# Two steps of a cross-attention kernel put in another order: SyncE's block writes ahead of its loads and store, and VectorE's turn of cn behind the result

## The chip, the cores and the metric

The kernel runs on one core of one Trainium2 chip. The metric is the device time of one execution in microseconds (us). Its engines here are TensorE (PE, matrix products and transposes), VectorE (DVE), ScalarE (ACT), GpSimd (POOL) and SyncE (SP), which only issues DMAs. Each engine works through its own instructions in the order in which they were written, and semaphores tie them together.

## What is computed

For each of 64 batch entries: text x (128 x 256) attends to two sources of 128 x 128, ctx and fside, each with its own layer norms and weights. Both results are added to x, then comes a layer norm and a dense layer with a residual.

```python
def _cma(x1, x2, ln1_g, ln1_b, ln2_g, ln2_b, Wq, bq, Wk, bk, Wv, bv, Wo, bo):
    x1n = _ln(x1, ln1_g, ln1_b)
    x2n = _ln(x2, ln2_g, ln2_b)
    q = x1n @ Wq + bq
    k = x2n @ Wk + bk
    v = x2n @ Wv + bv
    attn = jax.nn.softmax(jnp.einsum('bqe,bke->bqk', q, k) * scale, axis=-1)
    ctx = jnp.einsum('bqk,bke->bqe', attn, v)
    return ctx @ Wo + bo
out_a = _cma(text, audio, ...)     # audio = ctx, 64 x 128 x 128
out_v = _cma(text, video, ...)     # video = fside
output = out_a + out_v + text
residual = output
output = _ln(output, ln_g, ln_b) @ fc_W + fc_b
return output + residual
```

Everything is float32.

## The kernel before

**Pairs and periods.** The batch is worked through in 32 pairs of entries (PAIRS = 32). All engines run the same loop over periods t (run_periods): in period t each engine does its steps for several pairs at once, each step at its own distance from t. The order of the steps in a period is written out by hand in each engine's period(t). A step reaches another engine through a semaphore that counts pairs.

**The products.** Wq and Wk are multiplied together ahead of the loop, as are Wv and Wo, so per pair there remain: u = xn times the joined matrix (L953 to L958), the scores u times cn turned (L898), ac = attn times cn (L938), y (L968 to L973), and the dense layer f (L867 to L880). u, y and f are made of a high and a low part: ScalarE copies the high part out of PSUM (xT_hi, acT_hi, yT_hi), VectorE subtracts it to get the low part (xT_lo L731, acT_lo L614, yT_lo L609).

**cn turned.** cn is the normalised ctx and fside of a pair, made by GpSimd (normalise_c, L358). The scores need it transposed. For the first two pairs TensorE transposes it (TURNED_ON_PE = 2). From pair 2 on it goes another way: VectorE turns it in blocks of 32 x 32 (turn_c, L631, into turned), SyncE writes the blocks to scratch in DRAM (write_blocks, L268, one DMA of 256 KB) and reads them back at their final places (read_blocks, L275, four DMAs of 64 KB, into mixed). Both turned, scratch and mixed have two buffers. The waits in these steps:

```python
sp.wait_ge(turned_ready, p + 1 - TURNED_ON_PE)        # write_blocks(p)
sp.wait_ge(mixed_in[p % 2], mixes(p - 2))             # write_blocks(p), from pair 4 on
sp.wait_ge(written, 16 * (p + 1 - TURNED_ON_PE))      # read_blocks(p)
wait_pairs(sp, s_done, p - 1)                         # read_blocks(p)
dve.wait_ge(cn_ready, p + 1)                          # turn_c(p)
wait_pairs(dve, written, 16 * (p - 1 - TURNED_ON_PE)) # turn_c(p)
```

**SyncE's period t** reads the blocks of pair t + 1, loads pair t + 6 (x, ctx, fside: L259 to L261), stores the result of pair t - 4 (L286, which waits for VectorE's out_ready) and writes the blocks of pair t + 2.

**VectorE's period t** adds the result of pair t - 4 (L650), makes yT_lo of pair t - 3 and xT_lo of pair t + 1, takes the maxima of the scores (L604), the statistics of x (L637) and of ctx and fside (L642) of pair t + 4, acT_lo of pair t - 1, then turns cn of pair t + 2, inverts the sums of the softmax (L620), and adds y with its statistics (L664, L673).

**GpSimd's period t** makes the five small steps of the norms' scales for pair t + 3 (power, L343, is the long one), cn of pair t + 3, and attn of pair t (L366), which waits for VectorE's inv_sum. TensorE's scores of pair t (L898) wait for mixed_in; the last of its steps in a period are the transposes of yn, then those of attn (L829) and of xn (L912) open the next.

Of the kernel before, what the change touches and what calls it, by code (L numbers as in the profile page):

```python
# [42 lines left out]
TURNED_ON_PE = 2  # L43


def xattn_kernel(nc, x, ctx_in, fside, w_q, w_kv, w_o, fc_w, vector_cols, bias_rows, out):
# [4 lines left out]
    PAIRS = B // 2  # L51
# [15 lines left out]
    with es:  # L67
# [125 lines left out]
        def is_pair(p):  # L193

            return 0 <= p < PAIRS

        def wait_pairs(eng, semaphore, count):

            if count > 0:
                eng.wait_ge(semaphore, count)  # L200

        def run_periods(period, behind, ahead, before={}):

            for t in range(-ahead, PAIRS + behind):
                before.get(t, lambda: None)()
                period(t)
# [5 lines left out]
        def mixes(p):  # L212

            return 64 * ((p - TURNED_ON_PE) // 2 + 1)
# [17 lines left out]
        def is_last(p):  # L232
            return p == PAIRS - 1
# [14 lines left out]
        @block.sync  # L248
        def _(sp):
            sp.dma_start(cols[:, :], vector_cols).then_inc(cols_in, 16)  # L250
            for a in range(2):
                sp.dma_start(wq[:, a, :, :], w_q[a].rearrange("(k p) e -> p k e", p=P)).then_inc(wq_in[a], 16)

            def load(p):

                wait_pairs(sp, cn_ready, p - RING + 1)
                wait_pairs(sp, y_ready, p - X_RING + 1)
                arrived = loaded[p % X_RING]
                sp.dma_start(x_ring[:, p % X_RING], x_pairs[p]).then_inc(arrived, 16)  # L259
                sp.dma_start(raw[:, p % RING, 0], c_pairs[p]).then_inc(arrived, 16)  # L260
                sp.dma_start(raw[:, p % RING, 1], f_pairs[p]).then_inc(arrived, 16)  # L261

            def write_blocks(p):

                sp.wait_ge(turned_ready, p + 1 - TURNED_ON_PE)
                if p - 2 >= TURNED_ON_PE:
                    sp.wait_ge(mixed_in[p % 2], mixes(p - 2))
                sp.dma_start(scratch[p % 2], turned[:, p % 2].rearrange("p j m c -> p j (m c)")).then_inc(written, 16)  # L268

            def read_blocks(p):  # L270

                sp.wait_ge(written, 16 * (p + 1 - TURNED_ON_PE))
                wait_pairs(sp, s_done, p - 1)
                for j in range(4):
                    sp.dma_start(mixed[32 * j:32 * j + 32, p % 2].rearrange("p i m c -> p i (m c)"),  # L275
                                 scratch[p % 2, :, j, :].rearrange("(i p) n -> p i n", i=4)).then_inc(mixed_in[p % 2], 16)

            def store(p):
                w = p % 2
                if is_last(p):  # L280
                    for b, ready in enumerate((out_first_ready, out_ready)):
                        sp.wait_ge(ready, 1 if b == 0 else PAIRS)
                        sp.dma_start(out[2 * PAIRS - 2 + b], result[:, w, b, :]).then_inc(stored[w], 16)
                else:
                    sp.wait_ge(out_ready, p + 1)
                    sp.dma_start(out_pairs[p], result[:, w, :, :]).then_inc(stored[w], 16)  # L286

            def period(t):
                if TURNED_ON_PE <= t + 1 < PAIRS:
                    read_blocks(t + 1)  # L290
                if is_pair(t + 6):
                    load(t + 6)
                if is_pair(t - 4):
                    store(t - 4)
                if TURNED_ON_PE <= t + 2 < PAIRS:
                    write_blocks(t + 2)

            def load_wkv():
                for i in range(2):
                    sp.dma_start(wkv[:, :, i, :], w_kv[:, i].rearrange("a p e -> p a e")).then_inc(wkv_in[i], 16)  # L300

            def load_wo():
                sp.dma_start(rows[:, :, :], bias_rows).then_inc(rows_in, 16)
                sp.dma_start(wo[:, :, :, :], w_o.rearrange("a (k p) d -> p a k d", p=P)).then_inc(wo_in, 16)

            def load_wf():
                sp.dma_start(wf[:, :, :], fc_w.rearrange("(k p) d -> p k d", p=P)).then_inc(wf_in, 16)

            run_periods(period, 4, 6, before={-5: load_wkv, -4: load_wo, -3: load_wf})
            for s in range(2):  # L310
                sp.wait_ge(stored[s], 16 * (PAIRS // 2 + s))
# [226 lines left out]
        def _(dve):  # L538
# [89 lines left out]
            def turn_c(p):  # L628
                dve.wait_ge(cn_ready, p + 1)
                wait_pairs(dve, written, 16 * (p - 1 - TURNED_ON_PE))  # L630
                dve.transpose(turned[:, p % 2].rearrange("p j m c -> p m j c"),  # L631
                              cn[:, p % CN_RING].rearrange("p a b (j c) -> p (a b) j c", c=32)).then_inc(turned_ready, 1)
# [13 lines left out]
            def add_result(p):  # L646
                w = p % 2
                dve.wait_ge(f_done, p + 1)
                wait_pairs(dve, stored[w], 8 * (p - w))
                dve.tensor_tensor(flat(result[:, w]), f_bank(p, 0)[:, :], flat(y[:, p % RING]), ALU.add).then_inc(out_ready, 1)  # L650
# [40 lines left out]
            def period(t):  # L691
                w, v = t % 2, (t + 1) % 2
                if t == PAIRS - 1:
                    find_maxima(t, w)
                    y_stats(t - 2)
                    add_result(t - 4)
                    invert_sums(t, w)
                    normalise_last_attn(w)
                    ac_low(t, v)
                    yn_low(t, v)  # L700
                    add_y(t - 1)
                    return
                if t == PAIRS:
                    ac_low(t, v)
                    add_last_y(t - 1)
                    aggregate_last_y()
                    yn_low(t, v)
                    add_result(t - 4)
                    return
                if t == PAIRS + 1:  # L710
                    yn_low(t, v)
                    r = y_chain(t - 2) % RING
                    dve.wait_ge(norm_ready, y_chain(t - 2) + 1)
                    dve.tensor_scalar(yn[:, w, 1, :], y[:, (t - 2) % RING, 1, :], rstd[:, r, 7:8], offset[:, r, 7:8],
                                      ALU.mult, ALU.add).then_inc(yn_second_ready, 1)
                    add_result(t - 4)
                    yn_low(t + 1, w)
                    return
                if t == PAIRS + 2:
                    add_result(t - 4)  # L720
                    return
                if t == PAIRS + 3:
                    add_last_result(t - 4)
                    return
                if is_pair(t - 4):
                    add_result(t - 4)
                if is_pair(t - 3):
                    yn_low(t, v)
                if is_pair(t + 1):
                    dve.wait_ge(xhi_ready, t + 1 + 1)  # L730
                    dve.tensor_tensor(flat(xT_lo[v]), bank_xT[:, :], flat(xT_hi[v]).bitcast(FP32),  # L731
                                      ALU.subtract).then_inc(xlo_ready, 1)
                if t == -1:
                    make_m_lo()
                if t == 1:
                    make_f_lo()
                if is_pair(t):
                    find_maxima(t, w)
                if t == 1:
                    make_o_lo()  # L740
                if t <= -3:
                    x_stats(t + 4)
                    raw_stats(t + 4)
                if t == -1:
                    x_stats(2)
                    raw_stats(2)
                if t >= -1 and is_pair(t + 4):
                    x_stats(t + 4)
                if is_pair(t - 1):
                    ac_low(t, v)  # L750
                if t >= -1 and is_pair(t + 4):
                    raw_stats(t + 4)
                if TURNED_ON_PE <= t + 2 < PAIRS and t >= 1:
                    turn_c(t + 2)
                if is_pair(t):
                    invert_sums(t, w)
                if t == 0:
                    turn_c(t + 2)
                if is_pair(t - 1):
                    add_y(t - 1)  # L760
# [230 lines left out]
def flat(ap):  # L991

    ap = ap[:]
    names = " ".join("abcdef"[:len(ap.shape) - 1])
    return ap.rearrange(f"p {names} -> p ({names})") if len(ap.shape) > 2 else ap
# [34 lines left out]
```

## Time and profile before

| | |
|---|---|
| median of 3 runs | 268.33 us (265.13 to 268.88) |
| the profiled execution's own time | 267.8 us |
| its span in the trace | 266.0 us |
| busy: TensorE, VectorE, ScalarE, GpSimd | 95%, 82%, 76%, 65% |
| granted TensorE clock | 1.0 over the whole span |
| SyncE's longest wait | for scratch to be written, 84.8 us in 30 waits |

The span is what the trace covers of one execution; its time is 1.8 us more. All positions below are microseconds from the start of the span. The three runs of this kernel differ by 3.75 us, the profiled one lies between them.

### The profile page before, as it was taken

Reading aid. Unit: us, or ns where it says so; the run is one execution under the profiler, and the core shown is the slowest. Engines: PE = TensorE matmul, PEld = TensorE weight load, DVE = VectorE, ACT = ScalarE, POOL = GpSimd, SP = SyncE. Lnnn points to the kernel's source line nnn. Section 1 sums busy time; section 2 is a strip of 40 time slices with the busy share of each in tenths; the row PEclk is TensorE's granted clock in tenths of the full one; section 3 lists DMA queues with packets and bytes.
Section 4 is the critical chain, followed back from the end, with each engine's and each line's share of the span. In section 5 each row is a group of like instructions: output and inputs, shape, how many; then the busy total and the mean of one; then the engine's idle time right before and its main releaser. Section 6 shows DMA issues by size and latency. Waiting matters only on the chain.

```text
span 266.0 us, 6739 instructions
## 1 busy us (share of the span) xinstructions
PE 252.8 (95%) x2134; PEld 245.9 (92%) x2134; DVE 219.5 (82%) x415; ACT 200.9 (76%) x566; POOL 173.4 (65%) x359
## 2 busy tenths in 40 slices
PE   6799979999999999999898999999999999999995
PEld 6687879999999999899898999999999999999884
DVE  3587878989888888888787898888888899776784
ACT  3667877898888888769687678877888777896741
POOL 1689996776777667657666566677666766733340
PEclk9999999999999999999999999999999999999999
DMA  5974545435556654455663555666555564332104
GB/s 175 334 222 144 160 135 158 152 122 177 184 188 198 193 163 145 141 185 169 197 199 102 161 169 186 189 193 197 191 155 173 172 210 131 123 123 79 43 0 158
DMA packets 58501, 43.19 MB, mean 162 GB/s; under 512 B 4705, under 2 KB 54625, under 8 KB 58466
## 3 DMA queue, kind: packets, MB, share of 16 engines
q1 hardware_dynamic: 58466, 42.77, 51.8%
q8 instruction: 17, 0.28, 0.5%
q14 instruction: 18, 0.15, 0.2%
HBM read 26.49 MB, written 16.25 MB: 161 GB/s over the span
## 4 chain that ended last, share of the span: by engine, by line
PE 61%; DMA 14%; SPq 11%; POOL 5%; DVE 4%; issue 2%; ACT 1%; DVEq 0%; POOLq 0%
DMA scratch<-turned 11%; PE bank_s L898 8%; PE bank_ac L938 7%; SPq L275 5%; PE bank_u L953 4%; PE bank_u L958 4%; PE bank_y L973 4%; PE bank_u L954 4%; PE bank_y L968 4%; PE bank_y L969 4%; PE bank_pT L829 3%; PE bank_f L880 3%; PE bank_f L868 3%; PE bank_f L867 3%; PE bank_xT L912 3%; PE bank_ac L850 3%
## 5 line engine op out<-in xcount | busy, mean ns | idle before, releaser
L366 POOL TENSOR_TENSOR attn<-exps,inv_sum 128x512 f32<-128x512 f32 x31 | 32.3, 1041 | 40.6 <-DVE inv_sum L620 40.6
L358 POOL TENSOR_SCALAR cn<-raw,rstd,offset 128x128 f32<-128x128 f32 x128 | 56.0, 452 | 3.2
L343 POOL TENSOR_TENSOR power<-var_eps,minus_half 128x8 f32<-128x8 f32 (+2 forms) x37 | 54.3, 1466 | 2.9
L466 ACT ACTIVATE exps<-bank_s,neg_max 128x128 f32<-128x128 f32 x128 | 45.0, 371 | 1.0 <-DVE neg_max L604 1.0
L431 ACT ACTIVATE yT_hi<-bank_ac 128x512 fp32r<-128x512 f32 x28 | 16.7, 597 | 32.0 <-PE bank_ac L850 32.0
L453 ACT ACTIVATE xn<-x_ring,offset,rstd 128x256 f32<-128x256 f32 x64 | 35.1, 606 | 3.3 <-POOL offset L349 3.3
L480 ACT ACTIVATE yn<-y,offset,rstd 128x256 f32<-128x256 f32 x63 | 35.1, 622 | 2.3 <-POOL offset L349 2.3
L953 PE MATMUL bank_u<-xT_hi,m_hi 128*128 128x256 f32 x128 | 35.8, 302 | 0.0
L898 PE MATMUL bank_s<-mixed,uT 128*128 128x128 f32 x240 | 32.6, 279 | 3.3 <-DMA mixed<-scratch 3.3
L938 PE MATMUL bank_ac<-attnT,cn 128*128 128x128 f32 x256 | 34.0, 276 | 0.4 <-ACT attnT L441 0.4
L898 PEld LDWEIGHTS bank_s<-mixed,uT 128*128 128x128 f32 x240 | 29.1, 191 | 4.7 <-DMA mixed<-scratch 4.4
L954 PE MATMUL bank_u<-xT_hi,m_lo 128*128 128x256 f32 x128 | 33.1, 280 | 0.0
L731 DVE TENSOR_TENSOR xT_lo<-bank_xT,xT_hi 128x512 fp32r<-128x512 f32 x32 | 22.1, 691 | 12.9 <-ACT xT_hi L436 12.8
L968 PE MATMUL bank_y<-o_hi,acT_hi 128*128 128x256 f32 x126 | 32.5, 281 | 0.2 <-ACT acT_hi L460 0.2
L969 PE MATMUL bank_y<-o_lo,acT_hi 128*128 128x256 f32 x126 | 32.2, 279 | 0.0
L938 PEld LDWEIGHTS bank_ac<-attnT,cn 128*128 128x128 f32 x256 | 31.1, 192 | 0.6 <-ACT attnT L441 0.6
L867 PE MATMUL bank_f<-f_hi,yT_hi 128*128 128x256 f32 x120 | 30.6, 279 | 0.0
L868 PE MATMUL bank_f<-f_lo,yT_hi 128*128 128x256 f32 x120 | 30.4, 278 | 0.0
L609 DVE TENSOR_TENSOR yT_lo<-bank_ac,yT_hi 128x512 fp32r<-128x512 f32 x28 | 19.4, 691 | 10.3 <-ACT yT_hi L431 10.1
L460 ACT ACTIVATE acT_hi<-bank_ac 128x512 fp32r<-128x512 f32 x32 | 19.1, 598 | 11.5 <-PE bank_ac L938 9.4
L466 ACT ACTIVATION_READ_ACCUMULATOR exps<-bank_s,neg_max 128x1 f32 x128 | 27.2, 212 | 0.0
L341 POOL TENSOR_TENSOR var_eps<-stats,counts_eps 128x8 f32<-128x8 f32 (+2 forms) x36 | 7.2, 201 | 28.4 <-DVE stats L673 21.1
(154 smaller groups left out, 708.7 us busy)
## 6 DMA issues: line engine op xcount, KB each, us to landing
x_ring<-in_x SPq DMA_DIRECT2D x32, 256.0 KB, 2.8
out<-result SPq DMA_DIRECT2D x31, 256.0 KB, 3.3
scratch<-turned SPq DMA_DIRECT2D x30, 256.0 KB, 3.3
mixed<-scratch SPq DMA_DIRECT2D x120, 64.0 KB, 2.0
raw<-in_ctx SPq DMA_DIRECT2D x32, 128.0 KB, 2.8
raw<-in_fside SPq DMA_DIRECT2D x32, 128.0 KB, 3.2
wq<-in_Wq SPq DMA_DIRECT2D x2, 256.0 KB, 2.9
wkv<-in_Wkv SPq DMA_DIRECT2D x2, 256.0 KB, 4.9
```

The source lines that it names most:

```text
L343: pool.tensor_tensor(power[:, w, cols], var_eps[:, w, cols], minus_half[:, cols], ALU.pow).then_inc(power_done, 1)
L358: last = pool.tensor_scalar(cn[:, p % CN_RING, a, b, :], raw[:, r, a, b, :], rstd[:, r, i:i + 1], offset[:, r, i:i + 1], ALU.mult, ALU.add)
L453: last = act.activation(xn[:, w, b, :], x_ring[:, (t + 2) % X_RING, b, :], ACT.Identity, bias=offset[:, r, b:b + 1], scale=rstd[:, r, b:b ...
L466: last = act.activation(exps[:, w, i, :], bank_s[:, i * P:(i + 1) * P], ACT.Exp, bias=neg_max[:, w, i:i + 1], accum_out=exp_sum[:, w, i:i ...
L867: pe.matmul(o, yT_hi[slot][:, k, b, :], f_hi[:, k, :], start=(k == 0), stop=False)
L868: pe.matmul(o, yT_hi[slot][:, k, b, :], f_lo[:, k, :], start=False, stop=False)
L898: last = pe.matmul(bank_s[:, at:at + P], uT[:, slot, a, b, :], cT_ab, start=True, stop=True)
L938: last = pe.matmul(bank_ac[:, i * P:(i + 1) * P], cn[:, (t - 1) % CN_RING, i // 2, i % 2, :], attnT[:, v, i, :], start=True, stop=True)
L953: pe.matmul(u, m_hi[:, a, k, :], xT_hi[v][:, k, :], start=(k == 0), stop=False)
L954: pe.matmul(u, m_lo[:, a, k, :], xT_hi[v][:, k, :], start=False, stop=False)
L968: pe.matmul(o, acT_hi[v][:, 2 * a + b, :], o_hi[:, a, :], start=(a == 0), stop=False)
L969: pe.matmul(o, acT_hi[v][:, 2 * a + b, :], o_lo[:, a, :], start=False, stop=False)
```

## The change

On SyncE, write_blocks(t + 2) stands directly behind read_blocks(t + 1), ahead of load(t + 6) and store(t - 4), in every period. On VectorE, turn_c(t + 2) stands directly behind add_result(t - 4) in periods 3 to 29; in periods 0, 1 and 2 it stays where it was. Nothing is added or left out.

```diff
             def period(t):
                 if TURNED_ON_PE <= t + 1 < PAIRS:
                     read_blocks(t + 1)
+                if TURNED_ON_PE <= t + 2 < PAIRS:
+                    write_blocks(t + 2)
                 if is_pair(t + 6):
                     load(t + 6)
                 if is_pair(t - 4):
                     store(t - 4)
-                if TURNED_ON_PE <= t + 2 < PAIRS:
-                    write_blocks(t + 2)
...
                 if is_pair(t - 4):
                     add_result(t - 4)
+                if 3 <= t < PAIRS - 2:
+                    turn_c(t + 2)
                 if is_pair(t - 3):
                     yn_low(t, v)
...
-                if TURNED_ON_PE <= t + 2 < PAIRS and t >= 1:
+                if 1 <= t < 3:
                     turn_c(t + 2)
```

SyncE's queue in a period in the middle of the program, before, with the semaphores that each row waits for:

```order
L275 DMA mixed<-scratch 32x4x128 [waits s_done,written]
L275 DMA mixed<-scratch 32x4x128 x3
L259 DMA x_ring<-in_x 128x2x256 [waits y_ready,cn_ready]
L260 DMA raw<-in_ctx 128x2x128
L261 DMA raw<-in_fside 128x2x128
L286 DMA out_0<-result 128x2x256 [waits out_ready]
L268 DMA scratch<-turned 128x512 [waits mixed_in0,turned_ready]
```

The same period of the changed kernel:

```order
L275 DMA mixed<-scratch 32x4x128 [waits s_done,written]
L275 DMA mixed<-scratch 32x4x128 x3
L268 DMA scratch<-turned 128x512 [waits mixed_in0,turned_ready]
L259 DMA x_ring<-in_x 128x2x256 [waits y_ready,cn_ready]
L260 DMA raw<-in_ctx 128x2x128
L261 DMA raw<-in_fside 128x2x128
L286 DMA out_0<-result 128x2x256 [waits out_ready]
```

The write to scratch moved from behind the store to ahead of the loads; between it and the next period's first read, which waits for it (written), there now stand four DMAs, where there were none.

VectorE's queue in a period in the middle, before (result is pair t - 4, turned pair t + 2):

```order
L650 TENSOR_TENSOR result<-bank_f,y 128x512 [waits stored1,f_done]
L609 TENSOR_TENSOR yT_lo<-bank_ac,yT_hi 128x512 [waits yhi_ready]
L731 TENSOR_TENSOR xT_lo<-bank_xT,xT_hi 128x512 [waits xhi_ready]
L604 TENSOR_REDUCE neg_max<-bank_s 128x4 [waits exp_ready,s_done]
L637 BN_STATS stats<-x_ring 128x6 [waits norm_ready,loaded3]
L614 TENSOR_TENSOR acT_lo<-bank_ac,acT_hi 128x512 [waits achi_ready]
L642 BN_STATS stats<-raw 128x6 x2
L631 STREAM_TRANSPOSE turned<-cn 128x4x4x32 [waits written,cn_ready]
L620 RECIPROCAL inv_sum<-exp_sum 128x4 [waits attn_ready,exp_ready]
L664 TENSOR_TENSOR y<-bank_y,x_ring 128x512 [waits y_done]
L673 BN_STATS stats<-y 128x6 [waits norm_ready,y_ready]
```

The same period of the changed kernel:

```order
L650 TENSOR_TENSOR result<-bank_f,y 128x512 [waits stored1,f_done]
L631 STREAM_TRANSPOSE turned<-cn 128x4x4x32 [waits written,cn_ready]
L609 TENSOR_TENSOR yT_lo<-bank_ac,yT_hi 128x512 [waits yhi_ready]
L733 TENSOR_TENSOR xT_lo<-bank_xT,xT_hi 128x512 [waits xhi_ready]
L604 TENSOR_REDUCE neg_max<-bank_s 128x4 [waits exp_ready,s_done]
L637 BN_STATS stats<-x_ring 128x6 [waits norm_ready,loaded3]
L614 TENSOR_TENSOR acT_lo<-bank_ac,acT_hi 128x512 [waits achi_ready]
L642 BN_STATS stats<-raw 128x6 x2
L620 RECIPROCAL inv_sum<-exp_sum 128x4 [waits attn_ready,exp_ready]
```

The transpose of cn moved over six rows, from ahead of inv_sum to ahead of yT_lo and xT_lo. (L733 is the L731 of before.)

## Rows read from the trace of the kernel before

**Rows 1.** The page: the span, and busy time of each engine.
```profile
span 266.0 us, 6739 instructions
PE 252.8 (95%) x2134; PEld 245.9 (92%) x2134; DVE 219.5 (82%) x415; ACT 200.9 (76%) x566; POOL 173.4 (65%) x359
```

**Rows 2.** Busy us by engine in four stretches of 9, 9, 6, 3 periods.
```profile
38.91:104.32 65.41, 65.41 (x578) 65.41 (x577) 58.41 (x107) 53.72 (x153) 46.83 (x91) 1.00 0.54 168
104.32:174.80 70.48, 67.17 (x578) 65.94 (x577) 60.16 (x109) 53.97 (x154) 47.05 (x91) 1.00 0.56 170
174.80:218.83 44.03, 44.03 (x387) 43.90 (x385) 39.54 (x73) 35.99 (x103) 31.32 (x61) 1.00 0.59 184
218.83:240.68 21.85, 21.85 (x194) 21.85 (x193) 17.58 (x31) 17.99 (x52) 12.90 (x27) 1.00 0.38 126
```

**Rows 3.** The waits: total us, times, longest us.
```profile
PEld bank_s L898 <- DMA mixed<-scratch: 4.4, 5, 1.3
PE bank_s L898 <- DMA mixed<-scratch: 3.3, 4, 1.1
SPq L275 <- DMA scratch<-turned: 84.8, 30, 4.2
SPq L286 <- DVE result L650: 20.4, 6, 8.8
```

**Rows 4.** The chain that ended last: start us, us, what.
```profile
83.14 0.89 PE bank_s L898 x8
...
89.12 0.70 DVE result L650
...
90.36 3.67 DMA scratch<-turned
...
127.15 1.99 DMA mixed<-scratch
129.19 1.16 PE bank_s L898 x8
```

**Rows 5.** SyncE's queue in order of time, and the writes' time to landing.
```profile
120.52 2.01 SPq L286 DMA_DIRECT2D out<-result  x1
122.62 0.41 SPq L268 DMA_DIRECT2D scratch<-turned  x1
125.84 1.75 SPq L275 DMA_DIRECT2D mixed<-scratch  x4
127.68 0.39 SPq L259 DMA_DIRECT2D x_ring<-in_x  x1
...
129.71 0.41 SPq L268 DMA_DIRECT2D scratch<-turned  x1
...
DMA to landing us min/median/max: 2.0/3.3/4.9
```

**Rows 6.** One steady period in order of time: start us, us, engine.
```profile
63.19 1.73 POOL L358 TENSOR_SCALAR cn<-raw,rstd,offset 128x128 f32<-128x128 f32 x4
67.34 0.69 DVE L650 TENSOR_TENSOR result<-bank_f,y 128x512 f32<-128x512 f32 x1
67.87 1.64 POOL L343 TENSOR_TENSOR power<-var_eps,minus_half 128x8 f32<-128x8 f32 x1
68.41 0.69 DVE L609 TENSOR_TENSOR yT_lo<-bank_ac,yT_hi 128x512 fp32r<-128x512 f32 x1 [0.37 <-ACT yT_hi L431]
69.39 0.69 DVE L731 TENSOR_TENSOR xT_lo<-bank_xT,xT_hi 128x512 fp32r<-128x512 f32 x1 [0.28 <-ACT xT_hi L436]
70.72 0.39 PE L958 MATMUL bank_u<-xT_lo,m_hi 128*128 128x256 f32 x2
72.49 0.69 DVE L631 STREAM_TRANSPOSE turned<-cn 128x512 f32<-128x512 f32 x1
```

**Rows 7.** The same view early on, where GpSimd and turned overlap.
```profile
21.65 1.04 POOL L366 TENSOR_TENSOR attn<-exps,inv_sum 128x512 f32<-128x512 f32 x1
21.72 0.71 DVE L631 STREAM_TRANSPOSE turned<-cn 128x512 f32<-128x512 f32 x1 [0.20 <-POOL cn L358]
```

## The prediction

> **What bounds the kernel now.** I read the page first: TensorE is busy for 95% of the span at full granted clock, and the nearest other engine, VectorE, for 82% [rows 1]. So in steady state the time is TensorE's own work, and a change that only reorders VectorE and SyncE can give back no more than what TensorE loses by waiting. The question is how much that is, and where.
>
> The span cut at the starts of the transposes of xn (one per period) answers it [rows 2]. Nine periods from 38.91 take 65.41 us, 7.27 us each, and TensorE is busy in all of them. The next nine, from 104.32, take 70.48 us, and TensorE is busy for 67.17 of them. Then six take 44.03 us (7.34 each), and three take 21.85 us (7.28 each).
>
> The list of waits names the cause [rows 3]. The scores wait for the DMA that brings mixed in: 4.4 us in five waits (the weight loads' row; the matmuls' row, 3.3 us, is the same waits seen a little later and isn't added). SyncE's own queue waits 84.8 us in 30 waits for scratch to be written, 2.8 us in each period, and only 20.4 us, six times, for the result. The chain of waits confirms that SyncE is the one that is late [rows 4]: up to 83.14 it runs through TensorE, from 89.12 to 129.19 through SyncE's issues and the writes of scratch alone, and it comes back to TensorE when mixed lands at 129.19.
>
> One turn of SyncE shows why [rows 5]. From the write at 122.62 it sits still until the data has landed, 3.22 us. Then four reads of the blocks take it 1.75 us, three loads and the store together 2.03 us (127.68 to 129.71), and the next write is issued at 129.71: 7.09 us for the turn. The write's time to land is 2.0 to 4.9 us with a median of 3.3 [rows 5]. With the median the turn is 7.2 us, just the period of TensorE; with 4.9 it is 8.8 us, 1.5 us more. TensorE and SyncE are thus tied, with hardly a reserve, and each slow write (or an issue that sticks, such as the 2.01 us of a store) reaches the scores.
>
> **SyncE's new order.** write_blocks(t + 2) moves ahead of the three loads and the store; read_blocks(t + 2) still opens the next period. The landing of the write is now waited for while SyncE issues 2.03 us of loads and store. The turn becomes reads 1.75 + 0.09, then the larger of the landing and of (write 0.47 + 2.03 = 2.5 us): 5.1 us at the median landing, 6.7 us at the longest, both under 7.27. So SyncE can no longer fall behind by its own work. The landing itself is not dearer than before, since the write stands ahead of the loads' and the store's 768 KB rather than behind them; if it were as slow as the longest row, the sum doesn't change. The number of DMAs and their bytes are the same.
>
> SyncE will instead wait for turned_ready, and the loads and the store are queued behind that wait. Who waits for those: store(t - 4) frees a result buffer for VectorE two periods (14.5 us) later, and load(t + 6) is read first by the statistics four pairs ahead, two periods later. A shift of 1 or 2 us costs nothing in either. In periods 0 to 2 turned is still made late, so there load(6) to load(8) go behind that wait; the same two periods cover them. Cost taken: nothing; if the cover were gone, the longest of the early shifts (one turn of loads, 2.0 us) would be paid once.
>
> **The cn turned in front, on VectorE.** Without this move the write at SyncE's front would wait for a transpose that ends 5.8 us into the period (result at 67.34, turned at 72.49 plus 0.69) [rows 6]. With it, turned ends 1.4 us after the result starts (68.03 + 0.69 = 68.72). Its input is there: cn of the same pair comes from GpSimd's period before, 63.19 to 64.92 in this frame, over 3 us earlier. Then by the order of the rows, with full durations and no overlap: yT_lo would start at 68.72 instead of 68.41 (it waited 0.37 for ScalarE before), and xT_lo at 69.41 instead of 69.39 (it waited 0.28). So 0.69 us of work goes into 0.65 us of waiting, and xT_lo is late by 0.02. TensorE takes xT_lo from 70.72 on, 0.64 us after it ended; it is not touched. Later steps of VectorE's period are 0.6 us earlier; inv_sum then frees GpSimd's attn earlier, which TensorE wasn't waiting for. Cost taken: nothing, with a reserve of 0.6 us per period. If a step were late beyond that reserve, each 0.1 us would cost 27 times, 2.7 us.
>
> The new reserve of mixed, from one period start P (the result's start): write at P + 1.5, landed by P + 4.8 at the median and P + 6.4 at the longest, four reads issued 1.75 us, landed another 2.0 us later (the read at 127.15) [rows 4]: P + 8.6 to P + 10.2. The scores of that pair run two periods after those that start at P + 1.3 (83.14 + 7.27 = 90.41, against the result at 89.12): P + 15.8. There are 5.6 us in hand where now there are none, so that single outliers of 1.4 us no longer show.
>
> **A rule against this place of turned.** At its new place turned starts (68.03) while GpSimd computes power (67.87, for 1.64 us) [rows 6]. A row shows that pairing is harmless: turned at 21.72 started 0.07 us after GpSimd's attn (21.65, 1.04 us) and took 0.71 us, 0.02 over its usual 0.69, and attn took its usual 1.04 [rows 7]. By that row nothing is added.
> The Trainium skill, State Buffer page ("SBUF — State Buffer", section "SBUF: two separate sides"), says that a VectorE operation in a two-port mode shares an exclusively locked port pair with GpSimd, and that the later one blocks for the whole instruction. By that rule, if turned counted as such an operation, it would be held until power ends; the trace's one pairing does not show it, so the rule doesn't enter the sum.
>
> **The sum.** The first nine periods have no loss, and 65.41 us is what nine cost. Second stretch: 70.48 - 65.41 = 5.07 us back. Third: six periods at 7.27 are 43.6, so 0.42 us over; reads landed just in time there and cost a part of it, but TensorE was busy throughout, so I take half, 0.2. The last three periods have 0.05 over, taken as nothing. The start and the tail after 240.68 are unchanged. Together 5.3 us. The profiled execution took 267.8 us (span 266.0), so 267.8 - 5.3 = 262.5 us. Bounds: only the waits themselves come back (4.4 us): 263.4; everything above 7.27 a period comes back (5.5 us): 262.3. One profiled execution stands 0.5 us from the median of the timed runs, so the forecast's own range gets 0.5 below the lower bound: 261.8 to 263.4. The profiled time is 0.5 under the median of the three runs (268.33); these span 265.13 to 268.88, as luck with slow writes would give, and without the tie the new kernel should be steadier. I take 262.5 as its time in timed runs too.
>
> **Rivals.**
> - Only part comes back: something else is late in a few periods once mixed isn't (an x_ring load behind the write, an issue that sticks before a store, xT_lo in periods with a late ScalarE). For it: of the 5.5 us, TensorE's own busy time holds some that no wait explains. Against it: in 38.91 to 104.32 nothing else was late. About half comes back: 263.4 to 265.8, 12%.
> - The change doesn't do what it says: mixed stays late because the reads, now behind 768 KB of loads and store, land later, or the write does. The turn would exceed 7.27 us only with a landing over 5.4 us, above every write seen, and even then the 5.6 us in hand have to be used up first. 266 to 269, 7%.
> - Slower: turned is held by GpSimd's power until 69.51. Then turned ends at 70.20, yT_lo at 70.89, xT_lo at 71.58, while TensorE wants it at 70.72: 0.86 us late in each of the 27 periods from 3 on, 23 us, so about 286 us. It starts to cost when turned is held for over 0.6 us. Against it stands the row of 21.72. 3%; milder forms of it that end near 262 are in the forecast. This is the result that the State Buffer page of the Trainium skill would give if its rule applied here.
> - More comes back than I sum, under 261.8: 4%.
>
> **How the numbers follow.** The forecast, 261.8 to 263.4, has 74%. The range must leave out no more than 2 in 10: with the partial case nearly whole it goes from 261.7 to 265.6. A measurement of this kernel tells about 2% from no change, which is 262.96 us against 268.33. My forecast lies just beyond it: of the 74% I put some 53 below 262.96, with the 4 of the lowest case 57%. Slower by over 2% is 3%, the rest, 40%, is within 2%.
>
> **What the changed profile would show.** Right: waits of the scores for mixed gone or under 0.5 us; the nine periods from the tenth on take 65.4 to 66 us instead of 70.48; SyncE waits for turned in most periods, and for scratch about 1 us instead of 2.8; the chain of waits runs through TensorE from period 3 to the tail; idle before yT_lo and xT_lo on VectorE nearly zero. Wrong: a wait of TensorE's u for xT_lo, turned longer than 0.7 us or held before power's end, writes that land after more than 5.4 us, or a new wait of the statistics for a load.

## The result and the profile after

The changed kernel takes 265.49 us (median of 17 runs, 265.06 to 267.32), against 268.5 us before in the same runs (265.13 to 272.54). Between the medians it is 3.0 us (1.1%). The ratio is 0.9931 with a 95% interval of 0.9903 to 0.9958: about 0.7% faster, a gain clear of noise but under 2%. It is smaller than the difference of the medians because it leaves out runs over 1.5% above a kernel's fastest one, and that drops six of the 17 runs of the kernel before, which spreads by 7.4 us, and none of the changed one. The profiled execution took 265.49 us with a span of 263.7, so 2.3 us less than the 267.8 of before. I had forecast 5.3 us less, and 262.5 us. The time lies just inside the outer range (261.7 to 265.6) and outside the forecast proper (261.8 to 263.4): less than half of the gain came in that execution, and about half between the medians.

The part of the forecast that concerns SyncE came true. The page, first lines: TensorE is busy longer than before [rows 1], in a shorter span.

```profile
span 263.7 us, 6739 instructions
PE 254.1 (96%) x2134; PEld 247.7 (94%) x2134; DVE 218.5 (83%) x415; ACT 201.0 (76%) x566; POOL 173.5 (66%) x359
```

SyncE's list of waits (total us, times, longest) has turned over. It waits for turned instead of for scratch [rows 3], and TensorE's list has no line for mixed any more.

```profile
SPq L268 <- DVE turned L631: 74.2, 29, 4.0
SPq L286 <- DVE result L650: 22.4, 5, 8.7
SPq L275 <- DMA scratch<-turned: 5.2, 5, 1.2
```

The write of scratch also lands sooner from its new place, where no loads or store were issued just ahead of it: 2.1 us at the median and 2.9 at most, against 3.3 and 4.9 [rows 5]. The first line is the changed kernel's, the second that of the experiment below that has VectorE's half alone and so SyncE's old order:

```profile
DMA to landing us min/median/max: 2.0/2.1/2.9
DMA to landing us min/median/max: 2.3/3.3/5.5
```

It goes with the place in SyncE's queue: every version below with SyncE's new order has 2.1 us at the median, wherever VectorE's turn stands.

The same four stretches as in [rows 2], of 9, 9, 6 and 3 periods, answer where the other half went:

```profile
38.83:105.31 66.48, 66.48 (x579) 66.26 (x578) 58.24 (x108) 53.75 (x153) 46.84 (x91) 1.00 0.61 183
105.31:171.89 66.58, 66.58 (x578) 66.33 (x577) 59.34 (x110) 53.99 (x154) 47.06 (x91) 1.00 0.59 179
171.89:216.21 44.32, 44.32 (x386) 44.15 (x385) 39.53 (x74) 36.00 (x103) 31.33 (x61) 1.00 0.55 167
216.21:238.39 22.18, 22.18 (x195) 22.09 (x194) 17.37 (x31) 18.00 (x52) 12.90 (x27) 1.00 0.34 109
```

The second stretch went from 70.48 to 66.58, 3.9 us less. But the first, where nothing had been lost, went from 65.41 to 66.48, 1.1 us more, and the last two went from 65.88 to 66.50 together. Every period now costs 7.39 us on average, though the engine is busy and no line of the waits names a reason. (The loss of about 0.1 us at a time is hidden in the overlap of instructions. Even the weight loads, busy for 66.26 of 66.48 us, show only 0.22 us of the 1.07.)

The chain that ended last, start and duration, shows which step grew in every period but the first of the 27: the eight matmuls of ac (L940, the L938 of before) take 1.00 us instead of 0.89. The scores just ahead of them keep their 0.89.

```profile
60.28 0.44 PE bank_ac L852 x4
60.72 0.44 PE bank_pT L831 x4
61.15 0.44 PE bank_xT L914 x4
61.59 0.89 PE bank_s L900 x8
62.48 1.00 PE bank_ac L940 x8
```

The instructions in order of time say why. VectorE and TensorE's weight loads in one steady period of the changed kernel:

```profile
67.77 0.69 DVE L650 TENSOR_TENSOR result<-bank_f,y 128x512 f32<-128x512 f32 x1
68.38 0.70 DVE L631 STREAM_TRANSPOSE turned<-cn 128x512 f32<-128x512 f32 x1
69.00 0.65 DVE L609 TENSOR_TENSOR yT_lo<-bank_ac,yT_hi 128x512 fp32r<-128x512 f32 x1
69.81 0.69 DVE L733 TENSOR_TENSOR xT_lo<-bank_xT,xT_hi 128x512 fp32r<-128x512 f32 x1 [0.16 <-ACT xT_hi L436]
...
69.77 0.97 PEld L940 LDWEIGHTS bank_ac<-attnT,cn 128*128 128x128 f32 x8
```

And the first weight load of ac before, in the period of [rows 6]:

```profile
69.24 0.97 PEld L938 LDWEIGHTS bank_ac<-attnT,cn 128*128 128x128 f32 x8
```

Before, yT_lo started at 68.41 and ended at 69.10 [rows 6]; ac's first weights were loaded at 69.24, 0.14 us later. Now yT_lo ends at 69.65, and the weights are loaded at 69.77, 0.12 us later. The gap is 0.11 to 0.12 us in nearly every period, and also in the two versions below in which ac waits as here (VectorE's half alone, and the spare turn), so for this wait it is the least that the wait leaves between the two. (It isn't one for all waits: where y waits for acT_lo, the least gap is 0.05 us, as two experiments below show.) So ac had 0.02 us in hand, not a reserve. The wait is in the code: yn's transposes go to bank_ac, which ac overwrites, so ac waits for ylo_ready, that is, for VectorE to have read them.

### The profile page after: what moved, and what is told of

It is laid out like the page before. It is cut to its first block, busy times and chain, and to the rows that moved or that the text cites. A ratio compares the mean times of both kernels' runs of the same rounds, so it can differ in the third digit from the quotient of the medians.

```text
span 263.7 us, 6739 instructions
## 1 busy us (share of the span) xinstructions
PE 254.1 (96%) x2134; PEld 247.7 (94%) x2134; DVE 218.5 (83%) x415; ACT 201.0 (76%) x566; POOL 173.5 (66%) x359
## 4 chain that ended last, share of the span: by engine, by line
PE 85%; SPq 4%; DVE 3%; POOL 3%; DMA 2%; ACT 1%; issue 1%; DVEq 0%; POOLq 0%
PE bank_ac L940 11%; PE bank_s L900 10%; PE bank_y L975 5%; PE bank_u L960 5%; PE bank_y L970 5%; PE bank_y L971 5%; PE bank_pT L831 5%; PE bank_u L955 5%; PE bank_u L956 5%; PE bank_f L882 5%; PE bank_f L870 5%; PE bank_f L869 5%; PE bank_xT L914 5%; PE bank_ac L852 4%; DMA raw<-in_fside 2%; POOL cn L358 1%
## 5 line engine op out<-in xcount | busy, mean ns | idle before, releaser
L664 DVE TENSOR_TENSOR y<-bank_y,x_ring 128x512 f32<-128x512 f32 x31 | 21.4, 691 | 17.9 <-PE bank_y L975 17.7
L940 PE MATMUL bank_ac<-attnT,cn 128*128 128x128 f32 x256 | 35.9, 283 | 0.4 <-ACT attnT L441 0.4
L940 PEld LDWEIGHTS bank_ac<-attnT,cn 128*128 128x128 f32 x256 | 31.0, 191 | 1.3 <-ACT attnT L441 0.6
L900 PE MATMUL bank_s<-mixed,uT 128*128 128x128 f32 x240 | 31.7, 275 | 0.0
L733 DVE TENSOR_TENSOR xT_lo<-bank_xT,xT_hi 128x512 fp32r<-128x512 f32 x32 | 22.1, 691 | 8.9 <-ACT xT_hi L436 8.8
```

The source lines that it names most:

```text
L900: last = pe.matmul(bank_s[:, at:at + P], uT[:, slot, a, b, :], cT_ab, start=True, stop=True)
L940: last = pe.matmul(bank_ac[:, i * P:(i + 1) * P], cn[:, (t - 1) % CN_RING, i // 2, i % 2, :], attnT[:, v, i, :], start=True, stop=True)
```

## The experiments

The theory after the result: turned in front makes yT_lo end 0.12 us later (1.88 us behind result's start instead of 1.76), TensorE's ac waits for that in each period, and this takes away 2.7 us or more. Rivals: the write of scratch, which is now issued just as ac starts, disturbs ac; the turn beside GpSimd's power costs; SyncE's half needs VectorE's half. All times are medians; the first four ran on one chip, the next four on another, the last three on a third. The kernel before gave 267.82, 270.88 and 267.18 us there, with single runs from 261.91 to 272.79. The compared versions keep within 2.3 us from run to run (VectorE's half alone within 4.7), so I compare them with each other. Some of these comparisons cross chips. Two versions were timed a second time: SyncE's half gave 262.37 us and, on another chip, 262.23, the changed kernel 265.49 (its chip is not on record) and 264.80. So a difference of up to 0.7 us between versions on different chips says nothing. Where it matters, I also give the time of the 27 periods in the trace.

### The turn behind yT_lo

```diff
-                if 3 <= t < PAIRS - 2:
-                    turn_c(t + 2)
                 if is_pair(t - 3):
                     yn_low(t, v)
+                if 3 <= t < PAIRS - 2:
+                    turn_c(t + 2)
```

> The changed kernel, with the turn of cn one step further back on VectorE: behind yT_lo instead of ahead of it (periods 3 to 29). Theory (yT_lo): the products ac (L940 of the changed kernel) wait for yT_lo, since yn's transposes and ac share a bank; in the kernel before yT_lo ended 0.14 us ahead of the first weight load of ac, so the turn in front of it makes ac about 0.1 us late in each of 27 periods, 2.7 us. Here yT_lo is back at its old time and xT_lo, which has 0.6 us in hand, is 0.4 us late: ac takes 0.89 us again instead of 1.00, periods of 7.26 instead of 7.36, 262.5 to 263.2 us. Rival (the DMA): the write of scratch, which now starts just as ac does, slows it by reading turned; it still starts within 0.6 us of that place, so 265 to 266 us. Rival (GpSimd): turned beside power costs; it is still beside it, 265 to 266 us.

Measured: 266.07 us (265.67 to 266.89), half a microsecond longer than the changed kernel's first result. As a forecast of the time this missed. The chain was as I said as far as ac, which took 0.89 us again, so the late yT_lo does explain ac, and neither a write nearby nor power beside the turn lengthened it. But now y's matmuls were late. VectorE, and the weight load of y's low product:

```profile
68.89 0.69 DVE L609 TENSOR_TENSOR yT_lo<-bank_ac,yT_hi 128x512 fp32r<-128x512 f32 x1 [0.37 <-ACT yT_hi L431]
69.50 0.70 DVE L631 STREAM_TRANSPOSE turned<-cn 128x512 f32<-128x512 f32 x1
70.12 0.65 DVE L733 TENSOR_TENSOR xT_lo<-bank_xT,xT_hi 128x512 fp32r<-128x512 f32 x1
71.91 0.67 DVE L614 TENSOR_TENSOR acT_lo<-bank_ac,acT_hi 128x512 fp32r<-128x512 f32 x1
...
72.38 0.19 PEld L971 LDWEIGHTS bank_y<-o_lo,acT_hi 128*128 128x128 f32 x1
72.63 0.30 PEld L975 LDWEIGHTS bank_y<-o_hi,acT_lo 128*128 128x128 f32 x2
```

The load at 72.63 should follow that at 72.38 after 0.12 us; it comes 0.13 late, 0.05 after acT_lo ended at 72.58. It is 0.05 us after acT_lo's end in each of the periods in which y waits like this. In SyncE's half alone the gap is 0.13 us, so acT_lo has 0.08 us in hand: a second step with next to no reserve. I had checked xT_lo's 0.64 us only, and not what queues behind it.

### SyncE's half alone

```diff
                 if TURNED_ON_PE <= t + 1 < PAIRS:
                     read_blocks(t + 1)
+                if TURNED_ON_PE <= t + 2 < PAIRS:
+                    write_blocks(t + 2)
                 if is_pair(t + 6):
                     load(t + 6)
                 if is_pair(t - 4):
                     store(t - 4)
-                if TURNED_ON_PE <= t + 2 < PAIRS:
-                    write_blocks(t + 2)
```

> Only SyncE's half of the change: write_blocks ahead of loads and store, the turn of cn where it was before (5.8 us into the period). Theory (yT_lo): SyncE's write then comes at 5.9 us into the period and lands by 9.2 to 10.8; reads land by 15 us at most, before the scores at 15.8; no wait for mixed and no late yT_lo: 262.5 to 263.2 us. Rival (the turn in front is needed): loads and store are queued behind the late turn, reads come just in time, a part of the waits for mixed stays: 264 to 267 us.

Measured: 262.37 us (261.91 to 262.89). That is the time that I had forecast for the whole change. Two stretches of its trace, the first of nine periods and the second of eighteen, show 7.26 us per period throughout; TensorE's weight loads have no gap either:

```profile
39.29:104.63 65.34, 65.34 (x579) 65.34 (x577) 58.37 (x107) 53.80 (x153) 47.06 (x91) 1.00 0.57 171
104.63:235.31 130.68, 130.68 (x1155) 130.68 (x1153) 116.03 (x211) 108.09 (x307) 91.74 (x177) 1.00 0.56 172
```

SyncE waits for the late turn, 82.5 us in 30 waits, and it harms nobody:

```profile
SPq L268 <- DVE turned L631: 82.5, 30, 3.9
SPq L275 <- DMA scratch<-turned: 4.5, 4, 1.2
```

So the turn in front was not needed for mixed to be in time.

### VectorE's half alone

SyncE's period as before, VectorE's as in the changed kernel.

```diff
                 if is_pair(t - 4):
                     add_result(t - 4)
+                if 3 <= t < PAIRS - 2:
+                    turn_c(t + 2)
...
-                if TURNED_ON_PE <= t + 2 < PAIRS and t >= 1:
+                if 1 <= t < 3:
                     turn_c(t + 2)
```

> Only VectorE's half of the change: the turn of cn behind the result, SyncE in the old order. Theory: SyncE's turn of 7.1 to 7.2 us at the usual landing stays, so the waits for mixed stay, though a period of 7.36 on TensorE leaves SyncE 0.1 us more each: 267 to 270 us, with ac at 1.00 us. Rival (the late turn was what made mixed late): 265 to 266 us, and no wait for mixed.

Measured: 267.46 us (266.03 to 270.72), against 267.82 for the kernel before in the same runs. The ratio says the opposite, 1.008 (1.0025 to 1.013), but it leaves out the longest 18 of the 29 runs of the kernel before, so I take neither sign as shown. The wait for mixed is there, but small, 1.2 us in two waits instead of 4.4 in five, for in this execution TensorE's periods are 7.35 to 7.45 us long and SyncE's turn of 7.2 keeps up:

```profile
PEld bank_s L900 <- DMA mixed<-scratch: 1.2, 2, 0.8
SPq L275 <- DMA scratch<-turned: 82.9, 30, 5.1
```

The halves thus don't add up: VectorE's half costs about what the waits for mixed had cost, and hides most of them (in one trace; other runs of this version were up to 3.9 us longer). On its own it is about no change; on top of SyncE's half it costs 2.6 us on one chip, and 3.1 between the first results.

### A spare turn in front

SyncE's half, the turn where it was, and added behind the result a turn of the same data into a tile that nobody reads (added work).

```diff
+            def turn_spare(p):
+                dve.wait_ge(cn_ready, p + 1)
+                dve.transpose(spare[:, p % 2, :, 0:4].rearrange("p j m c -> p m j c"),
+                              cn[:, p % CN_RING].rearrange("p a b (j c) -> p (a b) j c", c=32))
...
                     add_result(t - 4)
+                if 3 <= t < PAIRS - 2:
+                    turn_spare(t + 2)
```

> SyncE's half alone, and on VectorE, where the change puts the turn of cn, a second turn of the same data into a tile that nobody reads (added work, periods 3 to 29); the real one stays where it was. Theory (yT_lo): occupying VectorE for 0.69 us there is what costs: ac at 1.00 us, 27 times 0.1 us over the version without the spare turn, 265.2 to 266 us. Rival (the DMA beside ac): the write is not at that place here, so ac stays at 0.89 and the time at 262.5 to 263.2 us.

Measured: 265.73 us (265.44 to 266.68), 3.4 us over SyncE's half alone, with ac at 1.00 us in 26 of the 27 periods. The write of scratch is not at that place here. What costs is VectorE's time ahead of yT_lo, not the write. The 27 periods take 199.57 us, as in the changed kernel (199.56).

### A spare turn of half the size

The same with half of the data, 0:2 instead of 0:4 and one of the two sources.

> As the spare-turn version (SyncE's half, and a spare turn in front that nobody reads), but the spare turn covers half the data, 0.4 us instead of 0.69. Theory (yT_lo): 0.4 us fit into the 0.37 us that VectorE sits idle ahead of yT_lo, so yT_lo is at most 0.05 us late: 262.3 to 263.6 us, against 265.7 for the full one. Rival (an operation at this place costs whatever its length): over 264.5 us.

Measured: 262.15 us (261.95 to 263.26), no dearer than without it. The 27 periods take 196.09 us. The first 0.4 us at this place are free, since VectorE waits for yT_hi there: the spare turn takes 0.43 us, and yT_lo ends 1.76 us behind the result's start as before. The next 0.3 us cost 3.6 us in all (265.73 - 262.15, on two chips; 3.5 us by the 27 periods), and yT_lo ends at 1.88. The end of the idle time lies between the two lengths.

### Another bank for yn's transposes

The whole change, both halves, but without what makes ac wait for yT_lo.

```diff
-            return bank_ac
+            return bank_cT
...
-                if yT_bank(p) is bank_ac:
-                    wait_pairs(pe, aclo_ready, p + 2)
+                if p < PAIRS - 4:
+                    pe.wait_ge(cT_ready, TURNED_ON_PE)
+                    wait_pairs(pe, ylo_ready, p)
                 elif p == PAIRS - 4:
                     pe.wait_ge(xlo_ready, PAIRS)
                 elif p == PAIRS - 3:
-                    pe.wait_ge(cT_ready, TURNED_ON_PE)
+                    pe.wait_ge(ylo_ready, PAIRS - 4)
...
-                    if t == PAIRS:
-                        pe.wait_ge(aclo_ready, t - 1)
-                    elif is_last(t):
-                        pe.wait_ge(ylo_ready, t - 3)
-                    else:
-                        wait_pairs(pe, ylo_ready, t - 2)
+                    wait_pairs(pe, aclo_ready, t - 1)
```

> The changed kernel, both halves, but yn's transposes go to bank_cT, which is free after the first two pairs, instead of sharing bank_ac with ac; the products ac then wait for acT_lo of the pair before and no longer for yT_lo. Theory (yT_lo): yT_lo is as late as in the changed kernel and nobody waits for it; ac takes 0.89 us, periods of 7.26, 262.2 to 262.9 us. Rival (the turn in front, or the write beside ac, slows TensorE by itself): still 1.00 for ac and 265 to 266 us.

Measured: 262.37 us (261.57 to 262.68). The turn stands in front, yT_lo is as late as in the changed kernel, and nobody minds:

```profile
67.70 0.69 DVE L650 TENSOR_TENSOR result<-bank_f,y 128x512 f32<-128x512 f32 x1
68.31 0.70 DVE L631 STREAM_TRANSPOSE turned<-cn 128x512 f32<-128x512 f32 x1
68.94 0.65 DVE L609 TENSOR_TENSOR yT_lo<-bank_cT,yT_hi 128x512 fp32r<-128x512 f32 x1
...
69.60 0.97 PEld L936 LDWEIGHTS bank_ac<-attnT,cn 128*128 128x128 f32 x8
```

The weights are loaded 0.01 us after yT_lo's end at 69.59, less than any gap seen where TensorE waits for VectorE here (0.12 us for yT_lo, 0.05 for acT_lo). The 27 periods take 196.02 us, the same as in SyncE's half alone, against 199.56 in the changed kernel. This settles the cause: with the same order on VectorE and SyncE, taking this one wait away gives the missing 3 us back.

### The turn behind acT_lo, and behind xT_lo

Both with SyncE's half.

```diff
                 if is_pair(t - 1):
                     ac_low(t, v)
+                if 3 <= t < PAIRS - 2:
+                    turn_c(t + 2)
                 if t >= -1 and is_pair(t + 4):
                     raw_stats(t + 4)
```

> SyncE's half, and the turn of cn behind acT_lo, ahead of the statistics of ctx and fside (periods 3 to 29). Theory (what counts is the low parts that TensorE takes at once: yT_lo for ac, acT_lo for y): nothing TensorE waits for stands behind it, 262.2 to 262.9 us. Rival (any move of the turn costs): 264 us or more.

Measured: 262.34 us (261.95 to 263.87), as expected: 0.68 us earlier than the old place, at no cost.

```diff
                     dve.tensor_tensor(flat(xT_lo[v]), bank_xT[:, :], flat(xT_hi[v]).bitcast(FP32),
                                       ALU.subtract).then_inc(xlo_ready, 1)
+                if 3 <= t < PAIRS - 2:
+                    turn_c(t + 2)
```

> SyncE's half, and the turn of cn behind xT_lo, ahead of the maxima (periods 3 to 29). Theory: with the turn behind yT_lo, acT_lo was 0.2 us late and y's low product 0.13 us late. Here yT_lo and xT_lo are on time, but no idle time is ahead of the turn, so the maxima, x's statistics and acT_lo are 0.62 us late, and y's low product 0.5 to 0.6 us: periods of 7.8, 276 to 279 us. Rival (acT_lo has a reserve, and the 266 us of the version behind yT_lo come from something else): 262 to 267 us.

Measured: 275.72 us (275.56 to 276.31), a little under what I gave. TensorE's list of waits has one line that grew, from 0.4 us in two waits (SyncE's half alone) to 11.4 in 27:

```profile
PEld bank_y L975 <- DVE acT_lo L614: 11.4, 27, 0.4
```

The 27 periods take 209.32 us, 13.3 more than 196.02. In 25 of them y waits, 0.53 us each; in the last two VectorE has no statistics of x left to take, and acT_lo is in time. It is less than the 0.62 us of work put ahead of acT_lo for two reasons that the trace shows: acT_lo is 0.59 us late against the result's start (4.47 us behind it instead of the 3.88 of before), and 0.08 of these were in hand. That leaves 0.51 us, and the usual period is 0.52 us longer. The miss behind yT_lo is explained by the same step.

### The changed kernel and SyncE's half side by side

> The changed kernel once more, beside SyncE's half alone on the same chip, so that the two can be told apart without the spread of the kernel before. Theory (yT_lo): 265.3 to 265.9 us, 3.0 to 3.5 us over SyncE's half alone, namely 0.1 us of ac in each of 26 periods and the slower y and f that come with it.

> SyncE's half alone once more: 262.0 to 262.8 us. Were its first result luck with slow writes, as the kernel before has, it would come out anywhere from 262 to 266 us in its runs.

Measured on one chip: 264.8 us (264.28 to 265.56) and 262.23 us (261.87 to 263.02). The difference is 2.6 us, less than the 3.0 to 3.5 that I gave. In the profiled execution each period is 7.35 us where it was 7.35 to 7.45 in the first one, so here only the 0.1 us of ac is lost in each, and the slower y and f are missing: the 27 periods take 198.35 us, 2.3 over SyncE's half (196.02), 0.09 in each of 26. That one execution was the longest of the 12, 265.56 us, because its first of the 27 periods starts 1.2 us later (40.05 instead of 38.83); so the missing y and f explain its periods, and only by inference the lower median. The kernel before spread from 261.91 to 271.29 us on this chip; its best run of 30 equals SyncE's half. That fits its waits being luck with slow writes, though I have no trace of that run.

### attn ahead of cn in period 2

SyncE's half, and on GpSimd one exchange:

```diff
-                if t == 1:
+                if t in (1, 2):
                     normalise_attn(t)
                 if is_pair(t + 3):
                     normalise_c(t + 3)
-                if 2 <= t < PAIRS - 1:
+                if 3 <= t < PAIRS - 1:
                     normalise_attn(t)
```

> SyncE's half, and on GpSimd in period 2 attn ahead of cn of pair 5 (as it stands in period 1 already). The longest wait that TensorE has left is the transposes of attn for attn of pair 2, 1.1 us near 38 us; attn stands there behind 1.75 us of cn while inv_sum is ready 1.0 us earlier. Expected: 0.8 to 1.0 us off, 261.3 to 261.8 us; if cn of pair 5 a microsecond later is late for somebody, or the wait only changes its name, no change.

Measured: 261.4 us (261.05 to 262.49), 0.8 us under SyncE's half on the same chip. The kernel before had a median of 267.18 us there, 2.2% more; the ratio is 0.9906 (0.9857 to 0.9955). The profiled execution was the longest of the 11 (262.49 us), so the gain is read from the medians; in its trace the period that starts at 31.32 takes 7.86 us where SyncE's half on that chip takes 8.80. TensorE's wait for attn went from 1.9 to 0.9 us:

```profile
PEld bank_pT L829 <- POOL attn L366: 0.9, 2, 0.6
```

This is the fastest version of the study. Its gain has nothing to do with the change; the longest wait left pointed to it.

## Why the prediction was right about SyncE and wrong about VectorE

**What bounds the kernel, SyncE's new order: right, and under-counted.** The waits for mixed are gone, SyncE waits for turned, and its landing wait fell from 84.8 to 5.2 us. SyncE's half alone gives 262.37 us. The loss that I left half in place (0.42 us of the third stretch) came back in full: 196.02 us for 27 periods against 201.77, so 5.75 us rather than 5.3. Some 0.9 us of it is no wait at all but the slower y and f of ten periods (last section); my "TensorE's own busy time holds some that no wait explains" was this. That 262.5 us is also the time of SyncE's half to the tenth is partly luck: I took 0.4 us too little back, and in the profiled execution of that version the 27 periods start 0.4 us later (39.29 instead of 38.91).

**The cn turned in front: wrong, by one term, and with it the forecast of 262.5 us.** The failed step is "Cost taken: nothing, with a reserve of 0.6 us per period". The term put at nothing cost 2.3 to 3.5 us over the 27 periods. The 0.6 us were xT_lo's alone. I let yT_lo slip by 0.31 us, from 68.41 to 68.72, and wrote down who takes xT_lo but not who waits for yT_lo. The dense layer f reads it much later. TensorE's ac isn't a reader of yT_lo at all; it waits for ylo_ready because it overwrites the bank that yT_lo was made from. The trace of before had the number: yT_lo ended 0.14 us ahead of ac's weights. The slip on the chip was smaller than 0.31 us, since operations without a dependence start 0.61 us apart and not 0.69; what was left over, 0.1 us, came in 26 periods. My own price, 2.7 us for each 0.1 us, was about right for the wait itself (2.3 us in the second trace of the changed kernel), and had nothing for the slower y and f. The sum now closes: 5.75 - 2.6 (26 times 0.1) - the slower y and f (0.09 us in each of 11 periods, 1.0 us) = 2.2 us, which is what the two traces give from 38.91 to 240.68 and from 38.83 to 238.39 (201.77 - 199.56). Of the signs that I had listed as wrong none is about yT_lo; the one that did show the miss is the nine periods from the tenth on, 66.58 us against my 65.4 to 66.

**That the move is needed: wrong.** I wrote that without it the write would wait for a transpose ending 5.8 us into the period, and didn't go on. By the same sum mixed would land between P + 13.0 and P + 14.6 against P + 15.8. SyncE's half alone shows that it is in time.

**The rivals.** The one that happened is the first, "only part comes back", in its last form: a VectorE step late for TensorE, but yT_lo and not xT_lo. I gave it 12% and looked for it in single periods, not in all. GpSimd's power didn't hold the turn: power starts at 68.23, the turn at 68.38, and they take their usual 1.64 and 0.70 us. That agrees with [rows 7]. If the turn is an operation that falls under the port rule of the Trainium skill's page "SBUF — State Buffer" (section "SBUF: two separate sides"), the rule didn't show here. Writes didn't land late.

**The chances.** 57% for faster by over 2% rested on the sum without yT_lo. With it the sum gives 267.8 - 5.75 + 2.6 = 264.6 us or, with the slower y and f, 265.7; both are within 2% of 268.33.

## What to carry to other kernels

Before moving a step ahead of others on an in-order engine, list for each step behind it not only who reads its output but who overwrites its input, and read from the trace how long after its end that engine starts. A gap near the least that such a wait leaves (here 0.12 us for one, 0.05 for the other) means no reserve, even if the list of waits shows nothing. When a change has two halves, cost each one alone; here the first gave 5.75 us and the second took about 3 of them for nothing. The loss of 0.1 us per period showed neither among the waits nor in the busy share here; comparing the time per period in a stretch that was clean before finds it at once.

## What I had not expected of the hardware

In versions where TensorE stalls a little, its y and f matmuls can take longer without waiting for anything that the trace shows: in the changed kernel's first trace the two blocks took 1.41 and 1.42 us instead of 1.38 and 1.36 in 11 of 27 periods, in the kernel before in 10, in VectorE's half alone in 14 and with the spare turn in 12, with granted clock 1.00. In SyncE's half alone and with another bank for yn it was none of 27. But in its second trace the changed kernel had the 0.1 us stall in 26 periods and none of these. What decides it stays open; it is worth 1.0 us of the changed kernel's first trace, so that of its 3.5 us over SyncE's half only the 2.5 us of ac are explained.
